# Two sets of mixer tables, and Q projected feature-major and gathered by DMA, in a one-core vision layer

### Which function is being tuned?

```python
# token mixer: per head h (256) and mode n (64)
w = -exp(log_w_real) + 1j * w_imag
dtA = w * exp(log_dt)[:, None]
Cm = C * (exp(dtA) - 1) / w
h = 2 * real(einsum('chn,hnl->chl', Cm, exp(dtA[:, :, None] * arange(512))))
# attention on layernorm(h): 16 heads, 32 features without and 64 with rotation
q = (x @ Wq).reshape(B, S, 16, 96)          # q_nope | q_rope
c_kv = x @ Wdkv                             # 128 latents
k_nope, v = split((c_kv @ Wukv).reshape(B, S, 16, 64))
k_rope = rope(x @ Wkr); q_rope = rope(q_rope)
attn = softmax(causal((q_nope @ k_nope.T + q_rope @ k_rope.T) / sqrt(96)))
h = h + (attn @ v).reshape(B, S, 512) @ Wo
# feed-forward on layernorm(h)
h = h + gelu(x @ proj1.T + proj1_bias) @ proj2.T + proj2_bias
```

### What does the change do?

The mixer's tables (pre, pim, vj_a, vj_b, za) get a second set, and VectorE makes the tables of the next chunk between the blocks of this one; the angles of group a move from GpSimd to VectorE. Q is projected feature-major: weights stand still, 256 tokens move, in four stages QR of four heads' rotary features (rotated by VectorE and GpSimd as before, now over features) and two stages QN. For that the rotary columns of Wq are reordered while the weights are split. The transposes QT, their PSUM bank and ScalarE's copies go; 48 DMAs per batch, each of 32 partitions by 1 KB, issued from SyncE's queue, put the heads into q_t, which now holds all 16. The load of h moves to ScalarE's queue, and the cos and sin tables are loaded in ten DMAs, not three.

```diff
+def weight_pieces(raw, split, chunk):
+
+    pieces = []
+    for half in range(2):
+        col = chunk * WCHUNK + half * 512
+        src, dst = raw[:, half * 512:half * 512 + 512], split[:, col:col + 512]
+        k, part = divmod(col // 512, 3)
+        if k < KD and part:
+            base = WQ + k * HEADS * DQK + HEADS * DH
+            src = src.rearrange("q (h i f) -> q h i f", i=2, f=ROPE // 2)
+            dst = split[:, base:base + HEADS * ROPE].rearrange("q (i h f) -> q h i f", i=2, f=ROPE // 2)[:, 8 * part - 8:8 * part]
+        pieces.append((src, dst))
+    return pieces
...
+        pim = sb("pim", [P, 2, HC, NI])
+        vj_a = sb("vj_a", [P, 2, HC, NJ])
+        vj_b = sb("vj_b", [P, 2, HC, NJ])
...
+        pre = [ctx.enter_context(nc.psum_tensor(f"pre{i}", [P, HC, NI], F32)) for i in range(2)]
+        za = [ctx.enter_context(nc.psum_tensor(f"za{i}", [P, NB, 2, HB * NA], F32)) for i in range(2)]
...
+                pool.wait_ge(whi_ready, 2 * k + 2)
+                for (src, high), (_, low) in zip(weight_pieces(wraw[:, k % 2, :], whi, k), weight_pieces(wraw[:, k % 2, :], wlo, k)):
+                    pool.tensor_tensor(low, src, high.bitcast(F32), ALU.subtract).then_inc(wlo_ready, 1)
             links = [0]
...
                     angles(n // NB + 1, "j")
-                    angles(n // NB + 1, "a")
...
                 if 1 <= k and k + 1 < NW:
-                    act.wait_ge(wlo_ready, k)
+                    act.wait_ge(wlo_ready, 2 * k)
...
-                    trigonometry(chunk + 1, "a")
+                    trigonometry(chunk + 1, "p")
                 move_out(first, 1)
                 if more:
-                    trigonometry(chunk + 1, "p")
+                    trigonometry(chunk + 1, "a")
...
+            for name in GROUPS:
+                scale_tables(0, name)
             for chunk in range(NCH):
-                for name in GROUPS:
-                    scale_tables(chunk, name)
-                for i in range(NB):
-                    products(chunk * NB + i)
-                    if i == 1 and chunk + 1 < NCH:
-                        reduce_angles(chunk + 1, "p")
+                more = chunk + 1 < NCH
+                products(chunk * NB)
+                if more:
+                    reduce_angles(chunk + 1, "p")
+                products(chunk * NB + 1)
+                if more:
+                    reduce_angles(chunk + 1, "a")
+                products(chunk * NB + 2)
+                if more:
+                    scale_tables(chunk + 1, "j")
+                    scale_tables(chunk + 1, "p")
+                products(chunk * NB + 3)
+                if more:
+                    scale_tables(chunk + 1, "a")
...
 FILL = {
-    4: [("QB", 0, 1), ("LOAD", 1, 0)],
+    4: [("LOAD", 1, 0), ("QR", 0, 3)],
     6: [("LNS", 1, 0)],
     7: [("LNR", 1, 0)],
     8: [("LNN", 1, 0)],
     10: [("XT", 1, 0)],
     11: [("XT", 1, 1)],
-    13: [("QN", 1, 0)],
+    13: [("QR", 1, 0)],
     14: [("CKV", 1, 0), ("KR", 1, 0)],
-    16: [("QN", 1, 1)],
-    17: [("QA", 1, 0)],
-    18: [("QA", 1, 1)],
+    16: [("QN", 1, 0)],
+    17: [("QR", 1, 1)],
+    18: [("QN", 1, 1)],
     20: [("V", 1, 0)],
     21: [("KRX", 1, 0)],
     22: [("KN", 1, 0), ("V", 1, 1)],
     STEPS: [("KN", 1, 1), ("WO", 0, 0), ("WO", 0, 1), ("LN2S", 0, 0)],
     STEPS + 1: [("LN2R", 0, 0), ("LN2N", 0, 0)],
-    STEPS + 2: [("QB", 1, 0)],
+    STEPS + 2: [("QR", 1, 2)],
     STEPS + 3: [("X2T", 0, 0), ("X2T", 0, 1)],
...
     def head_stages(step, ahead):
         before, after = [], []
-        if step == 0:
-            before.append(("QT", ahead, 0))
-        if step % 2 == 1 and step < HEADS - 1:
-            before.append(("QT", ahead, (step + 1) // 2))
         if 1 <= step <= HEADS:
...
+                    if stage == "QR":
+                        wait(sp, q_rope_ready, b, 4, n + 1)
+                        wait(sp, done["S"], b, HEADS, 4 * n + 4 - HEADS)
+                        for j in range(4):
+                            for i in range(2):
+                                sp.dma_start(q_t[32 * i:32 * i + 32, 4 * n + j, :],
+                                             q_cos[32 * j:32 * j + 32, n % 2, i, :]).then_inc(q_rope_in[n], 16)
+                    if stage == "QN":
+                        wait(sp, q_nope_ready, b, 2, n + 1)
+                        wait(sp, done["S"], b, HEADS, 8 * n + 8 - HEADS)
+                        for i in range(2):
+                            for j in range(4):
+                                sp.dma_start(q_t[ROPE:DQK, 8 * n + 4 * i + j, :],
+                                             q_nope[32 * j:32 * j + 32, n, i, :]).then_inc(q_nope_in[n], 16)
                     if stage == "LN2S":
                         wait(sp, h2_ready, b, 2, 2)
...
-                    if stage == "QA":
-                        add_rope(0, b, n)
-                    if stage == "QB":
...
             act.dma_start(cos_sin_t[:], rope_feat).then_inc(tables_in, 16)
+            for j in range(4):
+                rows = slice(32 * j, 32 * j + 32)
+                act.dma_start(cos_q[rows, :], rope_feat[0:32, :]).then_inc(tables_in, 16)
+                act.dma_start(sin_q[rows, :, :], rope_feat[ROPE:P, :].rearrange("(i f) s -> f i s", i=2)).then_inc(tables_in, 16)
             act.preload_act_table_set("natural_log_exp_and_others")
-            act.wait_ge(tables_in, 48)
+            act.wait_ge(tables_in, 160)
...
+                    if stage == "LOAD":
+                        wait(act, h2_stored, b, 16, -16)
+                        wait(act, xn_ready[1], b, 2, -2)
+                        for t in range(TT):
+                            src = mixed.rearrange("(t c a) h l -> t c h a l", t=TT, a=NA)[t, b[1]]
+                            act.dma_start(h_sb[:, b[1] % 2, t, :].rearrange("q (a l) -> q a l", a=NA), src
+                                          ).then_inc(h_in[b[1] % 2], 16)
...
                         wait(act, done["QN"], b, 2, n + 1)
-                        wait(act, done["QT"], b, 8, -8)
-                        act.activation(q_tok[:, half, n, :, ROPE:DQK], ps[:].rearrange("q (h d) -> q h d", h=HEADS),
-                                       ACT.Copy).then_inc(q_nope_ready, 1)
+                        if b[1]:
+                            act.wait_ge(q_nope_in[n], 128 * b[1])
+                        act.activation(q_nope[:, n], ps[:].rearrange("q (i s) -> q i s", i=2), ACT.Copy).then_inc(q_nope_ready, 1)
                     if stage == "KN":
...
                                        ACT.Copy).then_inc(x2_ready, 1)
-                    if stage == "QT":
-                        wait(act, done["QT"], b, 8, n + 1)
-                        wait(act, done["S"], b, HEADS, 2 * n - 2 if n >= 2 else 0)
-                        act.activation(q_t[:, n % 2], qt_bank[:], ACT.Copy).then_inc(qt_ready, 1)
...
                 dve.scalar_tensor_tensor(out=m, in0=meanvar[j][:, :, 0], scalar=-1.0, in1=y,
                                          op0=ALU.mult, op1=ALU.mult).then_inc(newton[j], 1)
-            def rotate(part, b, t, ps):
-
-                x = ps[:].rearrange("q (h d) -> q h d", h=8)
-                r = 2 * part + t
-                wait(dve, done["QA" if part == 0 else "QB"], b, 2, t + 1)
-                if part == 0:
-                    wait(dve, done["QT"], b, 8, -8)
-                wait(dve, q_rope_ready, b, 4, r - 1 if r >= 2 else 0)
-                dve.tensor_tensor(q_tok[:, b[1] % 2, t, 8 * part:8 * part + 8, 0:ROPE], x,
-                                  cos_sin[:, 0, t, :].unsqueeze(1).to_broadcast([P, 8, ROPE]), ALU.mult)
-                dve.tensor_tensor(q_rot[:, t].rearrange("q h (a d) -> q h a d", a=2),
-                                  x.rearrange("q h (a d) -> q h a d", a=2)[:, :, ::-1, :],
-                                  cos_sin[:, 1, t, :].rearrange("q (a d) -> q a d", a=2).unsqueeze(1).to_broadcast([P, 8, 2, ROPE // 2]),
-                                  ALU.mult).then_inc(rope_read, 1)
+            def rotate(b, n, ps):
+
+                x = ps[:].rearrange("q (i s) -> q i s", i=2)
+                wait(dve, done["QR"], b, 4, n + 1)
+                if n >= 2:
+                    dve.wait_ge(q_rope_in[n - 2], 128 * (b[1] + 1))
+                elif b[1]:
+                    dve.wait_ge(q_rope_in[n + 2], 128 * b[1])
+                dve.tensor_tensor(q_cos[:, n % 2], x, cos_q[:].unsqueeze(1).to_broadcast([P, 2, SEQ]), ALU.mult)
+                dve.tensor_tensor(q_sin[:, n % 2], x[:, ::-1, :], sin_q[:], ALU.mult).then_inc(rope_read, 1)
...
                         last = three(ps[:, 0:SEQ], [(weight(WKR + k * 2 * ROPE, 2 * ROPE), x_of(k, slice(0, SEQ))) for k in range(KD)])
-                    if stage in ("QN", "QA", "QB"):
-                        col = WQ + ("QN", "QA", "QB").index(stage) * 512
-                        last = three(ps[:], [(x_of(k, tile), weight(col + k * HEADS * DQK, 512)) for k in range(KD)])
```

(142 more changed lines are left out.)

12 lines of the change are left out of this document (1 added, 11 removed).

### What does the profiler show before the change?

One profiled execution on the slowest core, in us unless ns is written; L12 is line 12 of the kernel. 1 busy time (PEld: TensorE's weight loads), 2 busy tenths in 40 slices (PEclk: granted clock), 3 DMA queues, 4 the chain that ended last, 5 costly groups with the idle time before them and its releaser, 6 DMA issues. The chain is left out here.

```text
span 1840.8 us, 31286 instructions
## 1 busy us (share of the span) xinstructions
PE 1708.5 (93%) x10912; PEld 1410.2 (77%) x10912; DVE 782.6 (43%) x2369; ACT 817.7 (44%) x2172; POOL 662.4 (36%) x897
## 2 busy tenths in 40 slices
PE   1889699999999999999999986999999999999998
PEld 1888577777877778778778765888888888888887
DVE  8776256665555655566655552111211121112111
ACT  5651265655565655566555553232323232232321
POOL 2884154444454443454544437820202020101110
PEclk9999899999999999999999997999999999999999
DMA  1342101111001111001110004310101010101010
GB/s 52 120 129 93 39 1 35 36 35 35 13 24 35 36 35 32 12 28 36 36 35 24 13 35 150 119 69 0 68 0 68 0 68 0 68 0 68 4 42 23
DMA packets 64170, 79.10 MB, mean 43 GB/s; under 512 B 4657, under 2 KB 38065, under 8 KB 64049
## 3 DMA queue, kind: packets, MB, share of 16 engines
q1 hardware_dynamic: 61888, 71.33, 11.6%
q10 hardware_dynamic: 2160, 6.23, 1.2%
HBM read 43.98 MB, written 33.55 MB: 42 GB/s over the span
## 5 line engine op out<-in xcount | busy, mean ns | idle before, releaser
L1157 DVE TENSOR_TENSOR g_lo<-g_raw,g_hi 128x512 fp32r<-128x512 f32 x128 | 98.6, 770 | 545.4 <-ACT g_hi L1149 545.4
L1146 ACT ACTIVATE g_raw<-up_bank,b 128x512 f32<-128x512 f32 x128 | 88.3, 690 | 497.5 <-PE up_bank L1177 497.5
L706 POOL TENSOR_SCALAR probs<-probs,recips 128x128 f32<-128x128 f32 (+1 forms) x512 | 211.0, 428 | 199.5 <-DVE recips L902 199.5
L786 ACT ACTIVATE probs<-probs,neg_max 128x128 f32<-128x128 f32 (+1 forms) x512 | 226.7, 446 | 13.3 <-DVE neg_max L897 12.3
L1175 PE MATMUL up_bank<-x_hi,up_hi 128*128 128x512 f32 x512 | 201.2, 393 | 13.6 <-POOL up_lo L1126 13.5
L1177 PE MATMUL up_bank<-x_hi,up_lo 128*128 128x512 f32 x512 | 202.7, 396 | 0.0
L1187 PE MATMUL out_bank<-down_hi,g_hi 128*128 128x512 f32 x512 | 202.6, 396 | 0.0
L1188 PE MATMUL out_bank<-down_lo,g_hi 128*128 128x512 f32 x512 | 202.5, 396 | 0.0
L1189 PE MATMUL out_bank<-down_hi,g_lo 128*128 128x512 f32 x512 | 202.4, 395 | 0.0
L1176 PE MATMUL up_bank<-x_lo,up_hi 128*128 128x512 f32 x512 | 200.9, 392 | 0.0
L1110 POOL TENSOR_TENSOR x_lo<-x_raw,x_hi 128x512 fp32r<-128x512 f32 x28 | 35.4, 1288 | 422.9 <-ACT x_hi L1141 422.9
(11 more groups left out here) (173 smaller groups left out, 3393.0 us busy)
## 6 DMA issues: line engine op xcount, KB each, us to landing
mixed<-ystage SPq DMA_DIRECT2D x32, 256.0 KB, 2.0
h_sb<-mixed SPq DMA_DIRECT2D x32, 256.0 KB, 4.1
h_dram<-h_sb SPq DMA_DIRECT2D x16, 512.0 KB, 2.8
x_dram<-x_t SPq DMA_DIRECT2D x16, 512.0 KB, 3.7
x_raw<-x_dram SPq DMA_DIRECT2D x32, 256.0 KB, 5.7
res<-h_dram SPq DMA_DIRECT2D x8, 1024.0 KB, 5.6
out<-res SPq DMA_DIRECT2D x32, 256.0 KB, 2.1
wraw<-weights ACTq DMA_DIRECT2D x10, 512.0 KB, 4.3
```

The lines of the kernel that those rows point to most:

```text
L706: ins = pool.tensor_scalar(probs[:, n % RING, cols], probs[:, n % RING, cols], recips[:, n, t:t + 1], 1.0, ALU.mult, ALU.mult)
L786: ins = act.activation(probs[:, n % RING, cols], probs[:, n % RING, cols], ACT.Exp, bias=neg_max[:, n, t:t + 1], scale=-1.0, accum_out=sum ...
```

### How long did it take before?

| | |
|---|---|
| median of 3 runs | 1840.28 us (1838.75 to 1840.31) |
| profiled execution: its own time, its span | 1842.6 us, 1840.8 us |
| TensorE matmul busy (share of the span) | 1708.5 us (93%) |
| VectorE, ScalarE, GpSimd busy | 782.6, 817.7, 662.4 us |
| mean granted TensorE clock | 0.982 of full |
| clock, 46 to 184 us (mixer); 184 to 230 us (start of attention); 230 to 414 us (attention) | 0.93; 0.81; 1.00 |
| TensorE busy, 230 to 414 us | 44.3 to 44.5 of every 46 us |
| from issue to landing, median: mixed<-ystage, h_sb<-mixed | 2.0 us, 4.1 us |
| waits in the mixer: TensorE for VectorE's wts; for GpSimd's vt | 51.9 us, of which 39.6 before the first block; 7.2 us |
| waits in attention: TensorE's transposes of Q for GpSimd's rotated q_tok; of xn for GpSimd | 10.5 us; 18.7 us |

### What was predicted before the run?

TensorE was taken to bound attention, busy over 44 of every 46 us. Gains of 52 us in attention and 14 us in the mixer, less 3 us at attention's start, made 63 us: 1777 us, range 1742 to 1820 us.

### What happened to the run time?

Change in run time: -1.2%.

The changed kernel takes 1816.74 us (median of 4 runs, 1814.05 to 1818.48), the kernel before 1839.51 us: the ratio is 0.9878 (95% interval 0.986 to 0.9895), 22.8 us faster. The time lies in the forecast range, but the gain is about a third of the forecast 63 us.

The account below looks back on a forecast made before the run.

Parts of the forecast that it names:

- the forecast 63 us: Whole kernel: the predicted total gain, 52 us in attention plus 14 us in the mixer less 3 us at attention's start.
- Removing the transposes of Q: Attention, TensorE's queue: 128 groups of transposes at 0.47 us give 60 us, 16 waits of 0.65 us give 10 us.
- A third back: Attention: of 78 us freed on TensorE, a third returns as waits for VectorE, ScalarE and GpSimd, leaving 52 us.
- The feature-major projection: Attention's Q projection: 144 products of 256 columns replace 72 of 512 per batch, winning some 0.5 us each, 8 us in all.
- The mixer: Changes of chunk: a second set of tables closes most of TensorE's loss; 14 us taken, as VectorE's work per chunk grows.
- the forecast's upper bound of 18 us: Mixer: the most that a second set of tables could win at three changes of chunk, up to 18 us.
- The start of attention: The load of h, behind ten table loads on ScalarE's queue, costs 3 us once.
- The strongest way to the other side: Attention: 768 small gathers queue up on SyncE's queue, 64 landings of 2.0 us add 128 us, ending at 1905 us; slower 0.10.
- 52 us were forecast: Attention: the gain left of 78 us freed on TensorE after a third comes back as waits.

### Why was the prediction right in direction and wrong in size?

**What decided.** The change frees TensorE of 4.2 us per batch in attention, 67 us over 16 batches. But the 15 batch periods, in which 63 of these lie, shortened by only 21.9 us, mostly because TensorE then waits for the two layernorms: their statistics stand in VectorE's queue ahead of the maxima of the scores, and the normalised x (xn) ends a chain through VectorE, ScalarE and GpSimd. Two runs show it. With the transposes and ScalarE's copies of them left out of the kernel before, nothing else changed, the time fell by just 18.0 us (1842.28 to 1824.33 us), and TensorE got the same new waits: over 13 batches 18.2 us for the maxima and 21.8 us for xn, where they were 1.6 and 11.7 us. With the layernorms' statistics left out of the changed kernel it took 1776.23 us, the ratio to before fell from 0.9878 to 0.9649, and a batch from 54.3 to 52.2 us. How much of this is VectorE's time for the statistics and how much the length of the chain stays open.

**Removing the transposes of Q: right, and rightly sized.** The forecast had 60 us of transposes and 10 us of waits. Over 13 batches they took 3.53 and 0.66 us per batch, 16 x 4.2 = 67 us.

**"A third back": the step that failed.** The forecast named the place (steps without filling, the layernorm, the engines behind), but put the loss at a third, 26 of 78 us, without a row behind that share. Of the 63 us freed in the 15 batch periods, 41 us did not arrive, two thirds. Most is idle time that can be read: apart from the removed wait, TensorE's idle time per batch grew from 1.18 to 3.52 us, 35 us over 15 periods. Some 0.56 us per batch more is in longer distances between the starts of the products for the scores (S), the transposes of the probabilities (PT) and the product with V (PV); the traces don't tell why. A busy share of 96% hid that VectorE was only just on time: a wait that isn't there before a change has no row.

**The waits are not a matter of PSUM banks.** With a third PSUM bank for the scores, not two, the 17.3 us of waits for the maxima over 13 batches went, and 17.8 us of waits for xn and ahead of the probabilities' transposes took their place; the time was 1823.4 us, not less than the changed kernel's.

**The feature-major projection: 8 us forecast, 2.4 us measured.** The forecast took 0.11 us between starts from the latent projection, and 0.24 us for 512 columns. (With these, 72 x 0.24 - 144 x 0.11 is 1.4 us per batch, not the 0.5 us that it put: the sum hangs on digits that the rows don't have.) The new products start 0.117 us apart in the median, against 0.235 us. All products with x take 20.65 us per batch, where they took 20.80 us: 16 x 0.15 = 2.4 us won in all. That twice the weight loads cost nothing was right.

**The mixer: 14 us forecast, 7.8 us measured.** The forecast saw the wait at the change of chunk go and didn't ask what GpSimd does while VectorE makes its tables. Before, GpSimd stood idle for most of that; with the work spread, it subtracts the weights' low parts there, which reads SBUF, and the making of the table pim took 2.29 us, not 1.21 us, a product of 256 columns 1.49 us, not 0.41 us. When GpSimd wrote zeros there, which reads nothing, the kernel took 1806.22 us: these lengths came back, VectorE's chunk fell from 35.47 to 32.02 us, and the last block started 18.5 us earlier than in the kernel before. That this is near the forecast's upper bound of 18 us is luck in part: the bound took 1.7 us per change from a row of 28 products, which is only the first part of a block of 128. The whole block took 10.10 us, 3.0 us more than at the pace of the row before it, with the granted clock at 0.50 (1.2 GHz) in the first 3.26 us of it, right after the wait of 4.25 us. The Trainium skill, page "SBUF — State Buffer", section "Who interferes with whom", says that a VectorE instruction with two inputs in SBUF contends with a GpSimd instruction that reads SBUF, and not with one that only writes it. The traces agree: the tables (both inputs in SBUF) are stretched beside the subtraction (4.03 us for two) and not beside the zeros (0.99 us for two), and VectorE's block products, which have one input in PSUM, take 2.27 to 2.29 us in every run.

**The start of attention: 3 us lost forecast, 5.1 us measured.** From VectorE's last product in the mixer (wts) to the first statistics 20.25 us went by, and now 24.73 us. Up to the first table load both kernels take 14.87 us, so all of this 4.5 us lies behind it. The timeline shows ScalarE's queue busy with ten table loads from 178.92 to 183.58 us, then a function table, and the load of h issued at 185.03 us; before, SyncE issued it while ScalarE loaded tables. No run took this apart. The other 0.6 us, and the 4.2 us that the first batch was freed of, went by the first output projection: in that stretch TensorE was idle for 11.6 us, where it was 9.7 us, and its mean granted clock was 0.88, where it was 0.91.

**The strongest way to the other side: didn't happen.** The forecast feared up to 128 us of waits for the 768 small gathers. No product of TensorE waited for one; two weight loads did, for 2.2 us in the whole of attention.

### What carries over to other kernels?

When work leaves the engine that is busy 96% of the time, look at the stretch where it stands and ask when each other engine's result is ready in absolute time, not how busy those engines are: here more than half of a rightly counted gain (35 of 63 us) came back as idle time, most of it behind layernorms that had been just on time. Before elementwise work is moved so that it overlaps GpSimd, look at which of the two read SBUF in the same microsecond; work that was serial may have been cheap because its neighbour was idle. The cheapest way to price a removal was to leave the work out of the old kernel alone: that run gave 18 us, where 52 us were forecast, before any rewriting.

### What did the runs show of the hardware beyond expectation?

The gathers are small, but not free to issue. On SyncE's queue, in the trace after (start us, length us, instructions), 8 of 32 KB take 4.95 us:

```profile
608.81 4.95 SPq L675 DMA_DIRECT2D q_t<-q_cos  x8
...
637.92 4.94 SPq L682 DMA_DIRECT2D q_t<-q_nope  x8
```

That is 0.62 us each, so 48 take about 30 us of a batch of 54.3 us, by estimate from these rows. By the same estimate twice as many, 60 us, would not fit on this queue.
